# Message passing: the third head's weighted values on GpSimd, with four buffers and sums one pair later

**Profile.** One profiled execution on the slowest core, in us unless ns is written; L12 is line 12 of the kernel. 1 busy time (PEld: TensorE's weight loads), 2 busy tenths in 40 slices (PEclk: granted clock), 3 DMA queues, 4 the chain that ended last, 5 costly groups with the idle time before them and its releaser, 6 DMA issues. The chain is left out here.

```text
span 7506.2 us, 107004 instructions
## 1 busy us (share of the span) xinstructions
PE 5209.8 (69%) x21591; PEld 3956.9 (53%) x21591; DVE 5048.8 (67%) x8649; ACT 3786.8 (50%) x12665; POOL 2532.8 (34%) x2439
## 2 busy tenths in 40 slices
PE   0105646888833996788887788888778888866658
PEld 0004444555522884566665466666446666644446
DVE  6732695555544333899995399999449999932354
ACT  0002462222211331789995289998438999931213
POOL 0235775444421001444443344444334444420000
PEclk9997776777766998899998699999779999957779
DMA  2212214667731001778774377777347777720000
GB/s 70 61 47 63 70 31 138 202 199 202 207 109 41 0 0 48 217 232 233 231 232 133 104 225 231 233 232 233 101 129 232 232 232 233 224 69 6 2 14 17
DMA packets 758482, 1036.06 MB, mean 138 GB/s; under 512 B 160849, under 2 KB 615878, under 8 KB 758110
## 3 DMA queue, kind: packets, MB, share of 16 engines
q1 hardware_dynamic: 629250, 644.56, 26.4%
q0 software_dynamic: 129056, 389.87, 20.7%
HBM read 720.59 MB, written 311.85 MB: 138 GB/s over the span
## 5 line engine op out<-in xcount | busy, mean ns | idle before, releaser
L2430 ACT ACTIVATE at_wv<-at_kv,at_att 128x64 f32<-128x64 f32 x9408 | 2333.5, 334 | 79.2 <-DVE at_att L2520 77.7
L2380 POOL DMA_INDIRECT at_kv<-kvrows,at_pick x1176 | 1275.3, 1084 | 1700.8 <-PE at_pm L2412 1423.5
L2412 PE MATMUL at_pm<-at_wv,at_same 128*128 128x256 f32 x7056 | 1785.3, 389 | 0.0
L2412 PEld LDWEIGHTS at_pm<-at_wv,at_same 128*128 128x128 f32 x7056 | 1254.0, 191 | 122.1
L2474 DVE TENSOR_TENSOR at_qk<-at_pq,at_kv 128x1536 f32<-128x1536 f32 x588 | 1029.6, 1751 | 19.9 <-PE at_pq L2399 14.5
L2480 DVE TENSOR_REDUCE at_sc<-at_qk 128x24 f32<-128x1536 f32 x588 | 1028.6, 1749 | 10.3
L2410 PEld LDWEIGHTS at_pm<-at_kv,at_same 128*128 128x128 f32 x2352 | 399.8, 189 | 804.1 <-issue 328.1
L2410 PE MATMUL at_pm<-at_kv,at_same 128*128 128x64 f32 x2352 | 437.7, 268 | 551.0 <-ACT at_new L2450 310.8
L2399 PE MATMUL at_pq<-at_qw,at_here 128*128 128x256 f32 x2352 | 621.9, 388 | 77.9 <-DMA at_qw<-places 70.1
L2399 PEld LDWEIGHTS at_pq<-at_qw,at_here 128*128 128x128 f32 x2352 | 454.3, 194 | 152.5 <-issue 86.8
L850 POOL DMA_INDIRECT first_rec<-recs,first_o_pick x392 | 401.2, 1023 | 148.6 <-issue 120.5
(11 more groups left out here) (630 smaller groups left out, 8221.6 us busy)
## 6 DMA issues: line engine op xcount, KB each, us to landing
o_sums<-at_new SPq DMA_DIRECT2D x588, 320.0 KB
at_qw<-places SPq DMA_DIRECT2D x1176, 128.0 KB, 3.6
at_spread<-o_ranks SPq DMA_DIRECT2D x294, 256.0 KB, 4.2
o_sums<-ga_new SPq DMA_DIRECT2D x196, 272.0 KB, 3.4
g_ut<-places SPq DMA_DIRECT2D x392, 132.0 KB, 3.1
ga_spread<-o_ranks SPq DMA_DIRECT2D x98, 256.0 KB, 5.0
at_kv<-kvrows,at_pick POOLq DMA_INDIRECT x1176, 4.5
kvrows<-pj_kvo SPq DMA_DIRECT2D x39, 448.0 KB, 2.6
```

The lines of the kernel that those rows point to most:

```text
L2380: pool.indirect_dma_start(out=kv[:, c, t, :], out_offset=None, in_=g.kvrows[:, :], in_offset=bass.IndirectOffsetOnAxis(ap=pick[:, c // 2, ...
L2412: mm = pe.matmul(p[:, 0:D], own, wv[:, c % 2, t, h, :], start=(h == 0), stop=(h == G1 - 1))
L2430: ins = act.activation(wv[:, c % 2, t, h, s * DG:(s + 1) * DG], kv[:, c, t, (G1 + h) * DG:(G1 + h + 1) * DG], ACT.Copy, scale=att[:, c // ...
```

**Old kernel.**

- device time, median of 3: 7502.01 us
- the profiled execution: time, span: 7507.93 us, 7506.2 us
- busy share of the span: PE 69%, DVE 67%, ACT 50%, POOL 34%
- indirect gathers of keys and values (line 2380): 1176, 1084 ns each
- third head's product on VectorE (line 2487): 588, 690 ns each
- granted TensorE clock, mean: 0.867

**Computes.**

```
Q = (h @ Wq.T + bq).reshape(-1, H, DH)      # H = 4 heads, DH = 64
K = (h @ Wk.T + bk).reshape(-1, H, DH)
V = (h @ Wv.T + bv).reshape(-1, H, DH)
scores = einsum('ehd,egd->ehg', Q[src], K[tgt]) / sqrt(DH)
attn = softmax(scores, axis=-1)
msg = einsum('ehg,egd->ehd', attn, V[tgt]).reshape(-1, HID)
...
return segment_sum(proj, src, num_segments=n_nodes)
```

**Change tried.** The third head's product moves from VectorE's loop to GpSimd's, behind the gather of the same step. `wv` gets four buffers in place of two. The gather is asked for three pairs ahead (`ASK` from 4 to 3), the sums are made five pairs behind (`ADD` from 4 to 5), the eviction six (`KEEP`) and the store seven (`STORE`). All the waits for `weighted_v` become waits for `weighted_p`.

```diff
-    FETCH, WINDOW, ASK, SHOW, LOOK, WEIGH, ADD, KEEP, STORE = 6, 3, 4, 2, 1, 3, 4, 5, 6
+    FETCH, WINDOW, ASK, SHOW, LOOK, WEIGH, ADD, KEEP, STORE = 6, 3, 3, 2, 1, 3, 5, 6, 7
...
-        wv = r.sbuf("wv", [P, 2, 2, G1, D])
+        wv = r.sbuf("wv", [P, 4, 2, G1, D])
...
             @block.gpsimd
...
+                def weigh(n, i, b):
+                    c, turn = at(i, b, -WEIGH, RING)
+                    e.done(pool, "attended", four(i, b, -WEIGH))
+                    e.done(pool, "totalled", n - WEIGH, 4)
+                    pool.sem_inc(passed)
+                    pool.tensor_tensor(wv[:, c % 4, :, G1 - 1, :].rearrange("p t (s d) -> p t s d", d=DG),
+                                       over(kv[:, c, :, (2 * G1 - 1) * DG:2 * G1 * DG], 2, [P, 2, HG, DG]),
+                                       over(att[:, c // 2 % 2, c % 2 * 8:c % 2 * 8 + 8, G1 - 1].rearrange("p (t s) -> p t s", s=HG), 3, [P, 2, HG, DG]),
+                                       ALU.mult).then_inc(e["weighted_p"], 1)
+
                 def step(n, i, b):
                     if exists(n, ASK, EP):
                         ask(n, i, b)
+                    if exists(n, -WEIGH, EP):
+                        weigh(n, i, b)
...
             @block.scalar
...
-                        e.done(act, "totalled", n - WEIGH, 2)
+                        e.done(act, "totalled", n - WEIGH, 4)
...
             @block.vector
...
-                def weigh(n, i, b):
-                    c, turn = at(i, b, -WEIGH, RING)
-                    e.done(dve, "attended", four(i, b, -WEIGH))
-                    e.done(dve, "totalled", n - WEIGH, 2)
-                    dve.tensor_tensor(wv[:, c % 2, :, G1 - 1, :].rearrange("p t (s d) -> p t s d", d=DG),
...
-                    if exists(n, -WEIGH, EP):
-                        weigh(n, i, b)
```

More of the change, by code:

```diff
@@ L2330, in attend1 @@
         e = Ring(nc, r, ["shown", "matched", "looked", "paired", "scored", "topped", "centred", "exped", "summed", "inverted", "attended",
-                         "weighted_a", "weighted_v", "totalled", "kept"],
+                         "weighted_a", "weighted_p", "totalled", "kept"],
                  {"pick": 4, "kv": RING, "qw": 4, "spread": 2, "new": 2})
@@ L2386, in step @@
                         ask(n, i, b)
-                ring_steps(pool, step, EP, ASK, 0)
+                    if exists(n, -WEIGH, EP):
+                        weigh(n, i, b)
+                ring_steps(pool, step, EP, ASK, WEIGH)
             @block.tensor
@@ L2405, in total @@
                     e.done(pe, "weighted_a", n - ADD)
-                    e.done(pe, "weighted_v", n - ADD)
+                    e.done(pe, "weighted_p", n - ADD)
                     e.done(pe, "kept", n - ADD, 2)
@@ L2411, in total @@
                         for h in range(G1):
-                            mm = pe.matmul(p[:, 0:D], own, wv[:, c % 2, t, h, :], start=(h == 0), stop=(h == G1 - 1))
+                            mm = pe.matmul(p[:, 0:D], own, wv[:, c % 4, t, h, :], start=(h == 0), stop=(h == G1 - 1))
                     mm.then_inc(e["totalled"], 1)
@@ L2429, in weigh @@
                             k = c % 2 * 8 + t * HG + s
-                            ins = act.activation(wv[:, c % 2, t, h, s * DG:(s + 1) * DG], kv[:, c, t, (G1 + h) * DG:(G1 + h + 1) * DG], ACT.Copy,
+                            ins = act.activation(wv[:, c % 4, t, h, s * DG:(s + 1) * DG], kv[:, c, t, (G1 + h) * DG:(G1 + h + 1) * DG], ACT.Copy,
                                                  scale=att[:, c // 2 % 2, k, h:h + 1])
@@ L2481, in score @@
                                       AX, ALU.add).then_inc(e["scored"], 1)
-                def weigh(n, i, b):
-                    c, turn = at(i, b, -WEIGH, RING)
-                    e.done(dve, "attended", four(i, b, -WEIGH))
-                    e.done(dve, "totalled", n - WEIGH, 2)
-                    dve.tensor_tensor(wv[:, c % 2, :, G1 - 1, :].rearrange("p t (s d) -> p t s d", d=DG),
-                                       over(kv[:, c, :, (2 * G1 - 1) * DG:2 * G1 * DG], 2, [P, 2, HG, DG]),
-                                       over(att[:, c // 2 % 2, c % 2 * 8:c % 2 * 8 + 8, G1 - 1].rearrange("p (t s) -> p t s", s=HG), 3, [P, 2, HG, DG]),
-                                       ALU.mult).then_inc(e["weighted_v"], 1)
                 def step(n, i, b):
@@ L2518, in step @@
                         e.done(dve, "weighted_a", n - 5)
-                        e.done(dve, "weighted_v", n - 5)
+                        e.done(dve, "weighted_p", n - 5)
                         dve.tensor_tensor(att[:, s, :, :], ex[:, s, :, 0:G1], over(den[:, s, :], 2, [P, 4 * HG, G1]), ALU.mult).then_inc(e["attended"], 1)
@@ L2525, in _ @@
                 dve.wait_ge(set_up, 1)
-                ring_steps(dve, step, EP, SHOW, WEIGH)
+                ring_steps(dve, step, EP, SHOW, 2)
 def carry_sums(nc, o, width):
```

**After the run.** The edit hardly moved the run time (+0.25%).

The changed kernel takes 7523.38 us (median of ten runs, 7517.74 to 7534.47), against 7503.51 us before: a ratio of 1.0025, with a 95% interval of 1.0015 to 1.0035. It is slower by a quarter of a per cent, where 262 us less were forecast.

What follows compares the result with a forecast made beforehand. VectorE was taken to bound the kernel at 10.14 us a group; relieved of 1.2 us, it leaves ScalarE longest, at 9.25 with small waits. Over 294 groups that saves 262 us of 7502: 7240 us, between 7200 and 7360.

Steps and rivals of the forecast that it cites:

- forecast of 262 us less: Whole kernel: a group of two pairs falls from 10.14 to 9.25 us, over 294 groups, saving 262 us.
- the 1.2 us off VectorE's sum: VectorE: both third-head products of a group leave it, relieving it of about 1.2 us; it then needs some 8.9.
- ScalarE be the longest at 9.15: Message-pass group: ScalarE needs about 9.15 us, more than VectorE's 8.9 after the change.
- the upper end of the range: Whole kernel: 7360 us, as contention between VectorE and GpSimd or a GpSimd step near its limit eats part of the gain.
- the strongest way to the other side: VectorE stands still while GpSimd computes, needs about 11.1 us a group; about 7785 us; chance of slower 0.09.
- GpSimd had room: GpSimd: product 1.05 to at most 2.1 us; a step 3.2 to 4.3 us before issue, against 4.6 available.
- ScalarE runs without waits: ScalarE: four buffers and later sums give consumers a step of slack, so nearly no waits, 9.25 us a group.

**Why the forecast of 262 us less was wrong.**

**The main cause.** GpSimd's product and VectorE's operations with two inputs in SBUF do not run at the same time: VectorE is held until the product ends. VectorE bounds the message passes, at 10.14 us per group of two pairs of tiles. The change took about 1.2 us a group away from it and gave 1.28 us back: the centring (the maxima subtracted from the scores) went from 225 to 1162 ns (0.94 us), the division of the softmax from 208 to 482 ns (0.27 us), the match (a compare of two tables for the one-hot matrix of the sums) from 682 to 752 ns (0.07 us). A group then took 10.18 us. With one operand each of the centring, the division and the match moved to PSUM (the maxima, the sums of exponentials and a table), and only one copy a pass added, the changed kernel took 7186.53 us; the same move in the kernel before gave 7494.92 us. The Trainium skill's page "SBUF — State Buffer", in "SBUF: two separate sides", describes the port pair that VectorE and GpSimd share as "an exclusive lock, not a bandwidth split", taken by a VectorE operation with two SBUF inputs or in a two-port mode, or by a GpSimd operation. The trace agrees: a held centring ends 0.1 us after the product, and a reduction under a product, with one input, stays at 1.74 us. By that section of the Trainium skill whichever operation starts first has the pair. Here the records differ: centrings that start up to 0.64 us before the product are held all the same.

**The step that failed.** The forecast took the 1.2 us off VectorE's sum, arrived at 8.9 us a group, and let ScalarE be the longest at 9.15. The subtraction was right: the changed kernel's 10.18 us less the holds of 1.28 leave 8.90. What failed is that the sum left VectorE's other operations at their old lengths, with nothing put down for contention, while a second engine was to compute 2.1 us a group out of the same memory; they grew by 1.28 us a group. Contention appeared only as a reason for the upper end of the range, and as the strongest way to the other side, with VectorE standing still throughout GpSimd's work at 2.2 us a group and a time of 7785 us. That rival had the mechanism and missed the size. Most of VectorE's work, the 1.75 us products (one input in PSUM) and the 1.75 us reductions (one input), was never held: in three stretches of the trace after (3040 to 4010, 4325 to 5180 and 5610 to 6220 us), 371 of them overlap a product of GpSimd and none takes more than 1.76 us. What decided was therefore not how long GpSimd computes but which operations it meets.

**Why the short operation is hit so often.** Two products of 1.06 us fill a fifth of a group, so an operation of 0.2 us that came at a random time would seldom meet one. Of 238 centrings in those stretches 170 were held. All but one of these start 0.21 to 0.64 us before the product, during the gather ahead of it; two that start 0.69 and 0.70 us before it run free. The engines keep step with one another through their semaphores, so a collision recurs group after group; that the hold itself keeps this phase in place is argued, not shown. With the product moved ahead of the gathers this collision vanished (centring at 225 ns). The division (541 ns), the match (704 ns) and a compare with one input (866 in place of 478 ns) were then held for 0.74 us a group in all, against 1.28; a group took 9.64 us, again 8.90 without the holds, and the kernel 7372.68 us.

**What held.** GpSimd had room: its product took 1062 ns, at the lower end of the forecast 1.05 to 2.1 us; TensorE's wait for it in the changed kernel is 2.1 us in 700. With the three tensors in PSUM ScalarE runs without waits, as forecast: it is busy for 799.8 of the 800 us from 3100 to 3900. A group takes 8.99 us (97 groups from 3034.2 to 3906.4 us). The forecast was 9.25, or 9.15 with every wait gone, so ScalarE's need was put at least 0.16 us too high. That ScalarE alone is then the bound is not shown: VectorE stands idle for 0.24 us a group in that run, as in the changed kernel where it is the bound. For the product the Trainium skill's "GPSIMD Engine Reference", in "Performance versus the Vector engine", has about 2.6 cycles an element at 1.2 GHz, an estimate of 1.11 us for 512 elements. The trace agrees within 5%, at 1.06 us.

**The schedule is not free.** The forecast gave nothing for it. With the product left on VectorE, the four buffers, the later gather and the later sums alone took 7523.13 us, 20 us more than before. A pass got 7.1 to 8.5 us longer: in the first, 2.2 us are the longer emptying of a pipeline one pair deeper, and 4.7 us are 0.05 us a group, which go with longer idle time of VectorE before the division, from a cause that stays open. The whole measured loss is this; the move of the product came out even.

**What to carry to other kernels.**

When work moves from VectorE to GpSimd, go through what stays on VectorE and note where each operand lies: operations with two SBUF inputs were held for the whole of GpSimd's product, those with one input in PSUM were not. Moving one small operand of each of three such operations to PSUM took the changed kernel here from 7523 to 7187 us; turning the order of GpSimd's own instructions alone took it to 7373. An operation that gets longer at the same shape, as the centring from 225 to 1162 ns, can be a wait that the profile counts as busy.

**What was not expected of the hardware.**

The hold begins before the product's record does. In the kernel after, centrings that start up to 0.64 us before the product are held until it ends, though GpSimd is still at its gather by the record, and those that start 0.69 us before it or earlier are not; for the divisions the limits are 0.65 and 0.67 us. The early hold comes with a gather directly ahead. Over the whole trace 222 centrings, divisions and matches start 0.03 to 0.65 us before a product: the 213 whose product follows a gather within 0.05 us are all held, and the 9 whose product comes after GpSimd idled for 2.9 us or more all run free. With the product ahead of the gathers 212 of 215 ran free, after idle times of 0.6 us or more, and the 3 directly behind a gather were held. So one product of 1.06 us stretched an operation of 0.22 us to as much as 1.798 us. The gathers alone do no such thing: in the same three stretches of the kernel before, 237 of 240 divisions run under a gather, and none is longer than 0.21 us. VectorE seems to hold the gathers: there, those that meet its third-head product take 1.24 us on average and the others 0.94 us. No run was made for this by itself.

A compare with a single input was held too, when the product stood ahead of the gathers: up to 1.278 us against 0.478 us free. With the three tensors in PSUM it was held three times, up to 1.056 us. The Trainium skill's page "SBUF — State Buffer", in "SBUF: two separate sides", counts a VectorE operation in a two-port mode among those that take the shared pair; no run here shows which mode the compare uses.
